# Routing rows into fixed expert regions, with gated outputs added to token rows by indirect transfers

**Profiler page.** The page is one execution under the profiler, slowest core; times in us unless marked ns, Lnnn a source line. Parts: engine busy times, 40 slices in busy tenths (PEclk is TensorE's granted clock), DMA queues, the critical chain, the costliest instruction groups (busy, mean ns, idle before and its releaser), DMA issues. The chain is left out here.

```text
span 2331.0 us, 33913 instructions
## 1 busy us (share of the span) xinstructions
PE 2014.5 (86%) x12680; PEld 1028.2 (44%) x12680; DVE 1333.2 (57%) x2072; ACT 1217.8 (52%) x1706; POOL 580.7 (25%) x287
## 2 busy tenths in 40 slices
PE   7799999999996399997579999999999760999980
PEld 5322322322322299995313333333333250999970
DVE  6588888888885311214588887878877151111116
ACT  3499889898894011112317766767767610333320
POOL 2466666566563300003410000000000005000005
PEclk9899999999998599998759999999999975999995
DMA  8420000000002556564500000000000053555533
GB/s 250 169 93 12 14 13 19 12 12 16 12 8 73 184 182 225 208 232 135 139 28 8 15 8 15 8 8 15 8 8 1 2 170 113 179 182 181 183 128 104
DMA packets 103700, 196.30 MB, mean 84 GB/s; under 512 B 15766, under 2 KB 74134, under 8 KB 97526
## 3 DMA queue, kind: packets, MB, share of 16 engines
q1 hardware_dynamic: 96262, 179.09, 23.3%
q0 software_dynamic: 4608, 12.59, 1.7%
q10 hardware_dynamic: 2672, 2.49, 0.3%
HBM read 155.47 MB, written 38.14 MB: 83 GB/s over the span
## 5 line engine op out<-in xcount | busy, mean ns | idle before, releaser
L991 DVE TENSOR_SCALAR arena<-psum 128x1024 f32<-128x1024 f32 x416 | 492.9, 1220 | 118.2 <-PE psum L955 118.2
L1286 ACT ACTIVATE arena<-psum 128x512 f32<-128x512 f32 x832 | 435.0, 603 | 232.5 <-PE psum L1194 232.0
L1221 DVE TENSOR_REDUCE arena<-psum 128x1 f32<-128x802 f32 (+1 forms) x512 | 481.7, 986 | 126.8 <-PE psum L1164 125.1
L854 POOL TENSOR_TENSOR arena<-arena 128x2048 f32<-128x2048 f32 x112 | 402.6, 3600 | 229.0 <-DVE arena L991 229.0
L907 PE MATMUL psum<-arena 128*32 128x512 f32 x3328 | 400.5, 598 | 2.7 <-ACT arena L1022 2.5
L1022 ACT ACTIVATE arena<-arena 128x2048 f32<-128x2048 f32 x208 | 383.7, 1896 | 1.0 <-POOL arena L854 1.0
L1398 PE MATMUL psum<-arena 128*128 128x128 f32 x2720 | 318.5, 278 | 3.5 <-DVE arena L1456 3.5
L1398 PEld LDWEIGHTS psum<-arena 128*128 128x128 f32 x2720 | 317.7, 195 | 7.6 <-issue 4.6
L1164 PE MATMUL psum<-arena 99*128 99x512 bf16 (+2 forms) x1024 | 275.1, 352 | 31.5 <-DVE arena L1221 16.2
L1194 PE MATMUL psum<-arena 102*128 102x512 bf16 x832 | 268.6, 387 | 5.0 <-ACT arena L1286 3.1
L955 PE MATMUL psum<-arena 96*128 96x512 bf16 x832 | 225.4, 385 | 11.1 <-DMA arena<-q_parts 9.9
(11 more groups left out here) (159 smaller groups left out, 1197.4 us busy)
## 6 DMA issues: line engine op xcount, KB each, us to landing
arena<-in_w SPq DMA_DIRECT2D x55, 1024.0 KB, 5.0
arena<-in_w SPq DMA_DIRECT2D x23, 2048.0 KB, 8.0
arena<-q_parts SPq DMA_DIRECT2D x192, 64.0 KB, 2.2
arena<-k_parts SPq DMA_DIRECT2D x24, 416.0 KB, 8.3
arena<-sorted_in SPq DMA_DIRECT2D x62, 128.0 KB, 2.0
sorted_out<-arena SPq DMA_DIRECT2D x62, 128.0 KB, 1.8
sorted_in<-xnT SPq DMA_DIRECT2D x14, 512.0 KB, 8.1
q_parts<-arena SPq DMA_DIRECT2D x24, 256.0 KB, 2.2
```

The source lines that it names most:

```text
L854: pool.tensor_tensor(unit(ering, place(c, v, NE)), p, p, ALU.mult).then_inc(squared_pool, 1)
L991: dve.tensor_scalar(unit(pring, place(c, v, NN))[:, 2 * QC * (i % 2):2 * QC * (i % 2 + 1)], pair(i), 1.0, 1.0, ALU.add, ALU.max).then_inc( ...
L1221: dve.tensor_reduce(mx2[:, m // 2, m % 2:m % 2 + 1], slot[k][:, 0:hi - lo], AX.X, ALU.max).then_inc(mread, 1)
L1286: act.activation(ring[:, i % NW, :], b.bank[i % NS1][:, :], ACT.Exp).then_inc(exped, 1)
```

**Starting point.**

| what | value |
|---|---|
| median of 3 runs | 2331.17 us (2326.6 to 2332.53) |
| the profiled execution, its own time | 2332.93 us |
| its span in the profile | 2331.0 us |
| busy share: PE, DVE, ACT, POOL | 86%, 57%, 52%, 25% |
| bytes moved by the DMA engines | 196.30 MB |
| `route` of layer 0, and of layer 1, about | 737 to 817 us, 1861 to 1977 us |
| `experts` of layer 0, and of layer 1, about | 817 to 1071 us, 1977 to 2267 us |
| `project` of layer 1, and `combine`, about | 1071 to 1173 us, 2267 to 2331 us |

**Task.**

```python
# layer 0: top 1 of 8 experts, xn = layernorm(x)
logits = xn @ router_w + router_b
p = softmax(logits); e = argmax(p)
out = (silu(a) * g) @ w2[e] * max(p)        # a, g = split(xn @ w1[e])
x = x + out
# layer 1: top 2 of 8 experts, xn = layernorm(x)
w, idx = top_k(softmax(xn @ gate_W), 2); w = w / w.sum()
routed = sum over the two of w * (gelu(xn @ W1[e] + b1[e]) @ W2[e] + b2[e])
shared = 0.5 * gelu(xn @ shared_W + shared_b)
x = x + (layernorm(routed + shared) * gamma + beta)
```

**Change tried.**

- Each expert owns a fixed region of 2048 rows in `xs`, so a row's address is 2048 times its expert plus its rank in that expert; the rank needs only the chunks up to the row's own. Each chunk is therefore placed and scattered as soon as it is normalized and scored; the two routing lists `PE_ROUTE` and `ACT_ROUTE` give the order.
- A row carries two more words: the token's number plus one, and its gate (258 words instead of 256). The regions are 17 MB for each layer, all cleared in the first attention, piece by piece between its head groups.
- `experts` loads each tile at a row read from a register (`trow`), multiplies the output by the gate while it leaves PSUM, and GpSimd adds it to the token rows of an accumulator `acc` in HBM by an indirect transfer with addition. Empty rows go to spare rows of `acc`. Each such transfer waits until the one before it has landed.
- `acc` starts as the residual in layer 0 and as the halved shared expert in layer 1; both are stored in `route`. `project` of layer 1 reads it back with plain loads in place of gathers, and so does `combine`, which now takes the statistics of all 16 tiles at once. Gamma, beta and the addition of beta move into `experts`.

The core of the diff:

```diff
-        b.xs = [nc.dram_tensor(f"sorted_in{l}", (routing(l + 1)[1] * P, D), fp32, kind="Internal").ap()
+        b.xs = [nc.dram_tensor(f"sorted_in{l}", (E * CAP + P, ROW), fp32, kind="Internal").ap() for l in range(2)]
+        b.acc = [nc.dram_tensor(f"acc{l}", (S + P, D), fp32, kind="Internal").ap() for l in range(2)]
...
# project, layer 1
-                for t in range(NT):
-                    pool.indirect_dma_start(got[:, t, :], None, b.ys[0][:, :],
...
+                    act.dma_start(b.x[:, c * TC:(c + 1) * TC, :],
+                                  b.acc[0][c * QC:(c + 1) * QC, :].rearrange("(t p) d -> p t d", p=P)
+                                  ).then_inc(x_in[c], 16)
...
# attention0, after the loads of each head group
+                    for piece in pieces[len(pieces) * at // (NCH * G):len(pieces) * (at + 1) // (NCH * G)]:
+                        sp.dma_start(piece, zeros[:, 0:piece.shape[1]]).then_inc(b.cleared, 16)
...
# route
+            load_resident(sp, b, io, l)
+            sp.wait_ge(named, 2)
+            for t in range(2):
+                load_up(sp, b, io, l, t)
+            if l == 1:
+                sp.wait_ge(halved, 1)
+                sp.dma_start(b.acc[1][0:S, :].rearrange("(t p) d -> p t d", p=P), shared).then_inc(initial, 16)
+            sp.wait_ge(initial, 16)
...
+            def scatter(c):
+                pool.wait_ge(twin, 2 + (c + 1) * l)
+                pool.wait_ge(gated, top * (c + 1))
+                pool.wait_ge(placed, c + 1)
+                for r in range(top):
+                    for j in range(TC):
+                        pool.indirect_dma_start(
+                            b.xs[l][:, :],
+                            bass.IndirectOffsetOnAxis(ap=slot[:, c, r * TC + j:r * TC + j + 1], axis=0),
+                            rows[r][:, c * TC + j, :], None).then_inc(sent, 16)
...
+            norm(0)
+            norm(1)
+            dve.wait_ge(loaded, LOADS)
+            for c in range(NCH):
+                choose(c)
+                gates(c)
+                place(c)
+                if c + 2 < NCH:
+                    norm(c + 2)
+            name()
...
# experts
+                row = sp.value_load(b.trow[0:1, t:t + 1], min_val=0, max_val=E * CAP)
+                sp.dma_start(xt[t % NX], b.xs[l][bass.ds(row, P), :]).then_inc(rows_in[t % NX], 16)
...
-            def store(t):
-                sp.wait_ge(y_out, t + 1)
-                sp.dma_start(b.ys[l][t * P:(t + 1) * P, :], y[t % 2]).then_inc(stored[t % 2], 16)
...
+            for t in range(T):
+                pool.wait_ge(aimed, t + 1)
+                pool.wait_ge(y_out, t + 1)
+                if t >= 1:
+                    pool.wait_ge(stored, 16 * t)
+                pool.indirect_dma_start(b.acc[l][:, :], bass.IndirectOffsetOnAxis(ap=aim[t % NX][:, 0:1], axis=0),
+                                        y[t % NY], None, compute_op=ALU.add).then_inc(stored, 16)
...
                 dve.wait_ge(down, t + 1)
-                if t >= 2:
-                    dve.wait_ge(stored[k], 16 * (t // 2))
+                if t >= NY:
+                    dve.wait_ge(stored, 16 * (t - NY + 1))
...
# combine
-                        pool.indirect_dma_start(got[:, a, :], None, b.ys[l][:, :],
...
+                sp.dma_start(mixed[:, c * TC:(c + 1) * TC, :],
+                             b.acc[l][c * QC:(c + 1) * QC, :].rearrange("(t p) d -> p t d", p=P)
+                             ).then_inc(mixed_in[c], 16)
```

More of the change, by code:

```diff
@@ L57, with expert_tiles @@
 POOL_SHARE = 28
-def routing(top):
-    na = NT * top
-    return na, na + E - 1
+CAP = S
+ROW = D + 2
+def expert_tiles(top):
+    return NT * top + E - 1
 STATS = TC + 6
@@ L132, in build @@
         b.bank = [psum[:, 512 * i:512 * (i + 1)] for i in range(8)]
-        b.slot = sb("slot", [P, 2 * NT], u32)
-        b.gate = sb("gate", [P, 2, NT])
         b.texp = sb("texp", [P, 40], u32)
+        b.trow = sb("trow", [P, 40], u32)
+        b.spare = sb("spare", [P, 1])
         b.qd = [nc.dram_tensor(f"q_parts{l}", (3, D, S), bf16, kind="Internal").ap() for l in range(2)]
@@ L303, in project @@
         const = b.carve([P, SKP], bf16)
-        got = b.carve([P, NT, D])
     n = f"p{l}_"
@@ L318, in project @@
     with_bo = b.sem(n + "with_bo")
+    x_in = [b.sem(f"{n}x_in{c}") for c in range(NCH)]
     if l == 0:
@@ L321, in project @@
             "wk_in", "bk_in", "wv_in", "wq_in", "bo_in", "bk_row_in", "own_in"))
-        x_in = [b.sem(f"{n}x_in{c}") for c in range(NCH)]
         ktok_out, ctx_summed, sum_made, sum_out, lin_made, lin_out, less_made = (b.sem(n + x) for x in (
@@ L326, in project @@
     else:
-        mask_in, masked, const_made, mixed = (b.sem(n + x) for x in ("mask_in", "masked", "const_made", "mixed"))
-        gathered = [b.sem(f"{n}gathered{c}") for c in range(NCH)]
+        mask_in, masked, const_made = (b.sem(n + x) for x in ("mask_in", "masked", "const_made"))
     NST = 3 + (l == 0)
@@ L607, in values @@
                                           ALU.add).then_inc(ktok_out, 1)
[L609 to L614, removed]
             def norm(c):
[L617 to L620, removed]
+                dve.wait_ge(x_in[c], 16)
                 def free():
@@ L857, in _, with clearings @@
         def _(sp):
[L858 to L870, removed]
+            def clearings():
+                flats = [xs.rearrange("(p a) d -> p (a d)", p=P) for xs in b.xs]
+                wide = (E * CAP + P) // P * ROW
+                return [flat[:, at:min(at + DC * QC, wide)] for flat in flats for at in range(0, wide, DC * QC)]
             def load32(c, m):
@@ L887, in _ @@
             later = load_later(sp, b, io)
-            stores = clear_sorted()
+            pieces = clearings()
+            sp.wait_ge(zero, 1)
             for c in range(NCH):
@@ L898, in _ @@
                         load32(c, g // 2)
-            sp.wait_ge(b.cleared, 16 * stores)
+                    at = c * G + g
+                    for piece in pieces[len(pieces) * at // (NCH * G):len(pieces) * (at + 1) // (NCH * G)]:
+                        sp.dma_start(piece, zeros[:, 0:piece.shape[1]]).then_inc(b.cleared, 16)
+            sp.wait_ge(b.cleared, 16 * len(pieces))
             sp.wait_ge(b.later_in, 16 * later)
@@ L1329, in load_up @@
                  ).then_inc(b.w1_in[t % 2], 16)
-def experts(nc, b, io, l):
-    _, T = routing(l + 1)
-    b.used = b.expert_at
-    xt = [b.carve([P, D]) for _ in range(2)]
+PE_ROUTE = (("T", 0), ("S", 0), ("T", 1), ("S", 1), ("N", 0), ("Sh", 0), ("T", 2), ("N", 1), ("S", 2), ("Sh", 1),
+            ("T", 3), ("N", 2), ("S", 3), ("Sh", 2), ("N", 3), ("Sh", 3))
+ACT_ROUTE = (("N", 0), ("T", 0), ("N", 1), ("T", 1), ("E", 0), ("N", 2), ("T", 2), ("E", 1), ("Sh", 0), ("N", 3),
+             ("T", 3), ("E", 2), ("Sh", 1), ("E", 3), ("Sh", 2), ("Sh", 3))
@@ L1337, in experts @@
+def experts(nc, b, io, l):
+    T = expert_tiles(l + 1)
+    b.used = 0
+    NX, NY = 4, 3
+    xt = [b.carve([P, ROW]) for _ in range(NX)]
+    aim = [b.carve([P, 1], u32) for _ in range(NX)]
+    miss = [b.carve([P, 1]) for _ in range(NX)]
     xT = [b.carve([P, DC, P]) for _ in range(2)]
@@ L1339, in experts @@
     h = [b.carve([P, MC, P]) for _ in range(2)]
-    y = [b.carve([P, D]) for _ in range(2)]
-    n = f"e{l}_"
-    turned, turned_out, up, active, hidden, down, y_out = (
-        b.sem(n + x) for x in ("turned", "turned_out", "up", "active", "hidden", "down", "y_out"))
-    rows_in, stored = ([b.sem(f"{n}{x}{k}") for k in range(2)] for x in ("rows_in", "stored"))
+    y = [b.carve([P, D]) for _ in range(NY)]
+    bias = [b.carve([P, D]) for _ in range(2)]
+    if l == 1:
+        b.gamma = b.carve([P, D])
+        beta = b.carve([P, D])
+        b.after_experts = b.used
+    n = f"e{l}_"
+    turned, turned_out, up, active, hidden, down, missed, aimed, biased, y_out, stored = (
+        b.sem(n + x) for x in ("turned", "turned_out", "up", "active", "hidden", "down", "missed", "aimed",
+                               "biased", "y_out", "stored"))
+    rows_in = [b.sem(f"{n}rows_in{k}") for k in range(NX)]
+    last_in, with_beta = b.sem(n + "last_in"), b.sem(n + "with_beta")
     NH = 2
@@ L1351, in load_rows @@
             def load_rows(t):
-                sp.dma_start(xt[t % 2], b.xs[l][t * P:(t + 1) * P, :]).then_inc(rows_in[t % 2], 16)
-            def store(t):
-                sp.wait_ge(y_out, t + 1)
-                sp.dma_start(b.ys[l][t * P:(t + 1) * P, :], y[t % 2]).then_inc(stored[t % 2], 16)
+                if t >= NX:
+                    sp.wait_ge(y_out, t - NX + 1)
+                row = sp.value_load(b.trow[0:1, t:t + 1], min_val=0, max_val=E * CAP)
+                sp.dma_start(xt[t % NX], b.xs[l][bass.ds(row, P), :]).then_inc(rows_in[t % NX], 16)
             for t in range(2):
                 load_rows(t)
+            if l == 1:
+                for g, w in (("gamma", b.gamma), ("beta", beta)):
```

(174 more changed lines are left out.)

409 lines of the change are left out of this document (257 added, 152 removed).

**Outcome.** Run time went down by 1.5%.

The changed kernel takes 2295.4 us (median of 4 runs, 2294.06 to 2298.72), against 2330.96 us for the kernel before in the same comparison: a ratio of 0.9853, with a 95% interval of 0.9835 to 0.987. It is faster by 35.6 us. The forecast was 2250 us with a range of 2225 to 2285 us, so the direction came out and less than half of the gain did.

A forecast was written before the change was run, and what follows sets the result against it. The prediction took the expert stages as bound by TensorE, with the change acting on the gaps outside them. Savings of 34, 16, 28 and 10 us (88), less about 3 per expert stage, gave net 81: 2250 us, range 2225 to 2285.

The forecast's parts named there:

- the routing of layer 1: Layer 1 routing: scatters begun after the first chunk end some 40 us sooner, late store costs about 12; 34 us saved.
- The step that failed: Outside the expert stages TensorE mostly waits: 116 us of routing in layer 1, 80 in layer 0, 64 at the end.
- The late store of the accumulator: Layer 1 routing: the shared expert's 2 MB store comes late, behind the weights, and costs about 12 us.
- The routing of layer 0: 16 scatters, 20 us, and no wait for small loads before the first norm, but up weights follow expert choice; 16 saved.
- The end: Gathers of 48 us become about 12 us of plain loads, then about 24 us of other work; 64 becomes 36, 28 saved.
- The additions in HBM keep up: Expert stages: each addition takes perhaps 5 to 6 us, under the 7.4 us of a tile.
- The strongest way to a slower kernel: Layer 1 experts: additions of 11 us beside weight loads set the pace, 140 us more, 2390 us; slower given 0.04.
- how they end: Each expert stage ends with a scatter that must land, about 3 us more each.
- The projection: Projection of layer 1: 16 gathers and the mixing on VectorE go, an estimated 10 us saved.
- Clearing 34 MB instead of 8 MB: The clearing falls into an attention that moves little; no cost was counted.
- The sum: Savings of 88 us together, less about 3 us for each expert stage, given as net 81 us less.

**Why the prediction was right in direction and wrong in size.**

The main cause: the routing of layer 1 was forecast to shrink by 34 us and grew by 2 (116.2 to 118.3 us), because the change turned TensorE into the engine that sets its pace. With the sixteen one-row bias matmuls taken out, and nothing else changed, the kernel takes 2253.98 us instead of 2295.4 us, which is close to the 2250 us that was forecast; that run leaves out the shared bias. With the same sums made by products of 128 rows it takes 2262.4 us. The 35.6 us that were gained are those of the end of the kernel, where `combine` went from 64.2 to 27.2 us; that one term equals the whole gain is chance, since the others cancel.

- **The step that failed** is the claim that outside the expert stages TensorE mostly waits, so that scatters begun after the first chunk would end some 40 us sooner. TensorE was busy for only 38 of the 116 us before, and the forecast costed the scatters and the late store of the new routing, but never added up what the new code puts on TensorE. It had the shared expert's bias as matmuls in place of additions on VectorE, eight to eleven matmuls in each chunk to count ranks where two did for all chunks, and the shared products placed between one chunk's scores and the next. That made 89 us of busy time, 21.5 us for a chunk in which it never paused, so that each burst of eight scatters (10 us) was followed by 7 to 11 us of waiting for places. The runs took out the shared products and the bias; what the rank counts and the order cost by themselves was not tested.
- **Counted from the stage's start**, the last scatter ended after 109.5 us before and after 93.9 us now, 15.7 us sooner in place of 40. From there to the first product of the experts it took 6.6 us before and 24.4 us now, 17.8 us more in place of the 12 of the late store: the weights of the first two tiles, issued at 1930.40 us under the scatters before, now go out at 1951.82 us, behind the last scatter and ahead of the store. So of the 36 us that are missing, about 24 are late scatters and 6 the longer way from them to the experts; the other 6 were never in the forecast's own parts, for 40 less 12 is 28 and not 34. With the one-row bias products left out, the scatters end 42.0 us sooner in the stage than before, as forecast, and the stage is 36.7 us shorter; with the bias in products of 128 rows it is 29.7 us shorter. The last scatter before, after, and without the bias products:

```profile
1968.71 0.97 POOL L1619 DMA_INDIRECT sorted_in<-arena,slot  x1 [0.30 <-issue]
```

```profile
1943.55 0.96 POOL L1534 DMA_INDIRECT sorted_in<-arena  x1 [0.30 <-issue]
```

```profile
1915.08 0.96 POOL L1533 DMA_INDIRECT sorted_in<-arena  x1 [0.30 <-issue]
```

- **The clock made it worse.** The granted clock stayed at 0.50, the lower of its two levels (1.2 GHz), through that routing, while TensorE was busy for 78.5 of 78.5 us (1868.9 to 1947.4 us). The kernel before had 0.83 in its later chunks with TensorE busy for 82%. With the same sixteen bias products contracting 128 rows instead of one, the clock reached 0.66 to 0.90 and the kernel took 2262.4 us: 33.0 us hang on that form alone, nearly all of it by the clock, since at 0.50 a bias product took 1.22 us in the one-row form and 1.06 us with 128 rows. The Trainium skill, "TensorE: Matmul & The Clock Gate", section "What's actually happening", says that "the default state is throttled, and activity releases the throttle", by how busy the engine has been recently. The profile agrees that an idle TensorE is throttled (0.50 in the 47 us of scatters before), but busy time as the profile counts it did not release the throttle here. Why the form matters isn't shown; that it does in this routing is. Nor is it the only thing that goes with 0.50: with nearly all of the shared products left out, no one-row product remained, and TensorE was busy for 9.87 of 9.90 us at 0.50.
- **Other ways to relieve TensorE do as well.** With nearly all of the shared products left out the clock stayed at 0.50 and the kernel took 2256.24 us: GpSimd then waits at most about 1 us between its bursts and sets the pace. So it is the pace of TensorE that cost the time, and the clock is the larger part of why that pace was slow: of the 41.4 us that the bias products cost, 33.0 went with full rows.
- **The late store of the accumulator**, forecast to cost 12 us, lands 12.1 us after its issue. But moving the wait for it into the expert stage left the time at 2292.05 us, within the error of the changed kernel: the first rows, issued 13 us sooner, still came only after the 4 MB of weights and accumulator issued ahead of them. What the stage would take without this store was not tested.
- **The routing of layer 0 gained 10.6 us instead of 16**, in the same way: its last scatter ended 18.6 us sooner in the stage, but the first product of the experts came 13.3 us after it and 5.4 us before.
- **The end was better than forecast**: `combine` went from 64.2 to 27.2 us, 9 us more than the 28 expected, because the loads and the statistics overlap: the first statistics ran 3.9 us after the stage began, where 12 us of loads were forecast ahead of them, and all sixteen were done 5.5 us later. From the first statistics to the end it took 23.35 us, about as forecast (24).
- **The additions in HBM keep up**, as forecast: 1.55 us on GpSimd and 3.8 us to land, and the experts of layer 1 take 287.9 us against 287.1. The strongest way to a slower kernel, additions of 11 us that set the pace of layer 1, did not occur. What was mis-sized is how they end. The forecast counted 3 us for the last one of each layer; it was 6.0 and 6.5 us. In layer 1 the last waits 1.8 us for the one before it, and its own issue, landing and the barrier take 7.5 us more. The timeline of the changed kernel's end:

```profile
2254.64 1.55 POOL L1757 DMA_INDIRECT acc<-arena  x1 [5.47 <-DVE arena L1835]
2256.88 0.48 DVE L1835 SCALAR_TENSOR_TENSOR arena<-psum,arena 128x256 f32<-128x256 f32 x1 [2.19 <-PE psum L1729]
2259.20 1.55 POOL L1757 DMA_INDIRECT acc<-arena  x1 [3.00 <-DMA acc<-arena]
2266.66 2.04 SPq L1871 DMA_DIRECT2D arena<-acc  x4
```

  The last output is ready at 2257.4 us, waits for the addition before it until 2259.20, and `combine` starts at 2266.66.
- **The projection gained 3 us instead of 10.** The gathers and the mixing went, 19.5 us of GpSimd and 7.3 us of VectorE, but TensorE waited as long for ScalarE's copies ahead of the query products, 16.1 us before and 16.3 us after, so they do not seem to have set the pace. The 2 MB of plain loads run beside the context rows, and the main run of the key products starts 1.8 us later in the stage than before (12.1 us after its start against 10.3). No run tests either. The stage before, in the windows view (stretch, us; busy PE, PEld, DVE, ACT, POOL; clock; DMA share; GB/s), and after:

```profile
1074.15:1171.39 97.24, 54.22 (x149) 29.61 (x149) 57.59 (x140) 34.91 (x66) 52.44 (x48) 0.75 0.59 160
```

```profile
1067.17:1161.42 94.25, 54.09 (x149) 29.37 (x149) 50.27 (x124) 34.92 (x66) 32.93 (x31) 0.75 0.60 165
```

- **Clearing 34 MB instead of 8 MB** cost nothing that the trace shows: the first attention ended 2.7 us sooner than before.
- **The sum** of the forecast's terms is 82 us, not 81; nothing hangs on that.

**What to carry to other kernels.**

When a change spreads the work of a stage so that engines overlap, add up what each engine does in one step of the new pipeline, the idle ones above all: an engine that was busy for a third of the old stage paced the new one. An addition of a bias as a one-row matmul looks free beside idle TensorE time, but here it took as long as a full product, and among the others it went with the lower level of the clock; with 128 rows the same sums came 33.0 us sooner. What used to be loaded under a long step is exposed when that step moves forward: look at what then stands between the last scatter and the next stage. Additions in HBM by indirect transfers replaced gathers at no cost to the stage here, where a tile takes 7.4 us and one of them 4.6 us from its start to the next; its end costs about 6 us.

**What was not expected of the hardware.**

- With sixteen one-row products among full ones, TensorE's granted clock stayed at 0.50 through 78.5 us in which it was always busy; with the same products of 128 rows it was 0.66 to 0.90 between 1870 and 1910 us, and without them 0.73 to 0.83. With nearly all of the shared products left out it stayed at 0.50 too, though no one-row product remained. A one-row product of 256 columns in float32 was not shorter than one of 128 rows at the same clock (710 and 673 ns an instruction).
- An indirect transfer with addition took GpSimd 1.55 us against 0.97 us for a plain scatter, and landed 3.8 us after its issue against 2.7 us.
